# Zero-filling DMAs moved from SyncE's queue to ScalarE's, and four of a batch's 32 dispatch DMAs moved between the next batch's weightings

## The chip, the cores and the metric

One core of one Trainium2 chip runs the whole kernel in one launch. The metric is device time in microseconds (us), the median of several runs of the same program. Engines are named as in the profile: PE (matmul) and PEld (its weight loads), DVE (vector), ACT (scalar), POOL (GpSimd), SP (SyncE, which only issues DMAs). "ACTq", "SPq" and "POOLq" are the queues of instructions that an engine's sequencer carries out itself, the issuing of DMAs among them.

## The reference

One decoder layer in float32: B = 4 batches of S = 512 tokens, C = 256 channels.

```python
x = _layernorm(x + _L0_attn_ref(x, Wqkv, Wg, bg, Wp, bp))          # gated linear attention, 16 heads of 16
x = _layernorm(x + _L0_xattn_ref(x, ctx_1024, itok, ...))          # each token attends to 3 keys around its segment
x = _layernorm(x + _L0_ffn_ref(x, gate_w, gate_bias, Wg, Wu, Wd, Sg, Su, Sd))
...
qkv = (x @ Wqkv)...; gates = sigmoid(x @ Wg + bg)
q = elu(q * gates) + 1.0; k = elu(k * gates) + 1.0
kv = einsum('bhnd,bhne->bhde', k, v); out = einsum('bhnd,bhde->bhne', q, kv) / (q . sum(k) + 1e-08)
...
good = (k_idx <= q_seg) & (k_idx >= q_seg - LOOKBACK)              # LOOKBACK = 2
attn = softmax(where(good, (q_nope . k_nope + q_rope . k_rope) * scale, neg)); out = attn @ v @ w_out
...
rw = _route(x, gate_w, gate_bias)                                  # 8 of 64 experts for each token
expert_out = vmap(lambda gw_, uw_, dw_: _mlp(x, gw_, uw_, dw_))(Wg, Wu, Wd)
out = einsum('eth,te->th', expert_out, rw) + _mlp(x, Sg, Su, Sd)
```

## The kernel before

The program has two halves. The first takes the four batches through both attentions, the routing and the shared expert, in six **bodies** with three stages in flight: `body(c, a, b)` runs the input projections of batch c (`inputs`), the first attention of batch a (`first`) and the second attention, routing and dispatch of batch b (`second`). The six calls are (0, -, -), (1, 0, -), then a loop for (2, 1, 0) and (3, 2, 1), then (-, 3, 2), and `alone(3)`. This text counts them: the second body is (1, 0, -), the third (2, 1, 0), the fourth (3, 2, 1), the fifth (-, 3, 2). The second half, from about 500 us on, runs the routed experts over blocks of 128 rows, which are gathered by expert in a DRAM table, `rows` (the profile's `expert_rows`).

Each engine's program is an order written out by hand: its instructions run in that order, and semaphores tie the engines together. A tile t is 128 of a batch's 512 tokens. What the change and the steps below touch:

- **The zero fill.** `rows` needs padding at the head of each expert's region: one DMA from `pad` to 128 rows for each of 64 experts, with runs of 321 floats (10,272 KB). Two of the three accumulator tables in DRAM, `acc[1]` and `acc[2]`, have to be zeroed: two DMAs of 2,048 KB from `zero`. SP issues all three between `next_rest(1)` and its loop (L435 and L438). They count on `st_pad`, which is waited on only ahead of the second half.
- **SP's loop** starts with `next_x(b + 2)`: wait until the projections of batch b + 1 have been made, then load `xT` of batch b + 2 (L360), which PE reads in `project_in` (L570).
- **ACT in the third body** starts with `project_in(1, 3)`: `gate` and `vs` out of PE's banks (L1005, L1006), and later has, in this order, `project_in(2, 0)` and the `softmax` of batch 0 (`ex`, L1056). At the end of the second body stands `products_sum` (`wsum`, L992).
- **DVE in the third body**: the scores of batch 0 (L1314), in between `gated(1, 3)` (`qk`, L1260), which reads `gate`, then `maximum` (`lg`), then `softmax` (`den` from `ex`, `at`), then for each tile `weigh` (`p1`, L1349), `latents` (`cl`, L1357: the sum of DVE's `p1` and POOL's `p2`).
- **POOL in a body**: `weigh` of the four tiles (`p2` from `at`, L1786; the third and the fourth wait for `cl` of two tiles before), `keys`, `residual` (`xb`, L1743, which DVE's `x1p` waits for), `windows`, `norm1`, `norm2`, `gather`, `differences`, and last `dispatch`: for each tile and each of its 8 choices one indirect DMA that scatters 128 rows of `stg` to `rows` at the addresses of `slot` (L1795). A batch has 4 x 8 = 32 of them.

Of the kernel before, what the change touches and what calls it, by code (L numbers as in the profile page):

```python
# [36 lines left out]
P = 128  # L37
B, S, C = 4, 512, 256
NT = S // P
# [10 lines left out]
E, TOPK, NG, TOPG, GE = 64, 8, 8, 4, 8  # L50
# [3 lines left out]
XW = C + 1 + E  # L54
# [3 lines left out]
NACC = 3  # L58
# [8 lines left out]
CREDIT = 1  # L67
# [3 lines left out]
def decoder_layer(nc, a_in):  # L71
    ctx = ExitStack()
    with ctx:
        part = [ctx]

        def sb(name, shape, dt=F32):
            return part[-1].enter_context(nc.sbuf_tensor(name, shape, dt))

        def sem(name):
            return ctx.enter_context(nc.semaphore(name))  # L80

        def dram(name, shape, dt=F32):
            return nc.dram_tensor(name, shape, dt, kind="Internal").ap()
# [3 lines left out]
        rows = dram("expert_rows", (E * RG, XW))  # L87
        acc_all = dram("acc", (NACC * RA, C))
        acc = [acc_all[i * RA:(i + 1) * RA, :] for i in range(NACC)]
# [38 lines left out]
        zero = sb("zero", [P, 512])  # L128
        pad = sb("pad", [P, XW])
# [144 lines left out]
        ld_w0, ld_bg, ld_wc, ld_w1, ld_w2, ld_in, st_fill, st_pad, st_blk, ld_tab, w_ld, ld_x, gath, disp, disp2 = (  # L274
            sem(s) for s in ("ld_w0", "ld_bg", "ld_wc", "ld_w1", "ld_w2", "ld_in", "st_fill", "st_pad", "st_blk", "ld_tab", "w_ld", "ld_x", "gath", "disp", "disp2"))
# [7 lines left out]
        sm = {s: sem(s) for s in COUNTED + ["dv_chain", "po_own"]}  # L283
# [7 lines left out]
        def n(b, per, c):  # L291

            return b * per + (c + CREDIT)

        ALL, FIRST, REST = slice(0, NT), slice(0, NT // 2), slice(NT // 2, NT)
# [4 lines left out]
        def tiles(ts):  # L300
            return range(ts.start, ts.stop)
# [4 lines left out]
        def parts(c, a, b):  # L306


            def runner(batch):
                def run(step, *args):  # L310
                    if batch is not None:
                        step(batch, *args)
                return run

            return runner(c), runner(a), runner(b)
# [7 lines left out]
        def batches(eng, body):  # L323

            body(0, None, None)
            body(1, 0, None)
            with eng.Fori(0, B - 2) as b:
                body(b + 2, b + 1, b)
            body(None, B - 1, B - 2)
            body(None, None, B - 1)  # L330
# [19 lines left out]
        def _(sp):  # L350
# [73 lines left out]
            def sums(b):  # L424

                for t in range(NT):
# [5 lines left out]
            keys(0)  # L432
            next_rest(1)

            sp.dma_start(rows.rearrange("(e r) c -> r e c", e=E)[0:P],  # L435
                         pad[:].unsqueeze(1).broadcast_to([P, E, XW])).then_inc(st_pad, 16)
            for i in range(1, NACC):
                sp.dma_start(acc[i][0:B * S, :].rearrange("(t p) c -> p t c", p=P),  # L438
                             zero[:, 0:C].unsqueeze(1).broadcast_to([P, B * NT, C])).then_inc(st_pad, 16)
            with sp.Fori(0, B - 2) as b:  # L440
                next_x(b + 2)
                keys(b + 1)
# [522 lines left out]
        def _(act):  # L965
# [24 lines left out]
            def products_sum():  # L990
                act.wait_ge(sm["pe_set"], 5 + CREDIT)
                f(wsum[:], X2[0:LAT, 0:C], ACT.Copy).then_inc(sm["ac_set"], 1)  # L992
# [116 lines left out]
            def body(c, a, b):  # L1109
                if c is None and a is None:  # L1110
                    return alone(b)
                inputs, first, second = parts(c, a, b)
                setup = a is not None and b is None
                first(project_in, 3)
                first(exponent, 3)
                first(context)
                first(transpose_q)
                first(mean_key)
                first(attend)
                inputs(project_in, 0)  # L1120
                second(softmax)
                first(spread)
                inputs(project_in, 1)
                if setup:
                    products_qk()
                second(latents, 0)
                for k in range(KC):
                    first(normalize, k)
                if setup:
                    products_vo(0)  # L1130
                second(latents, 1)
                inputs(exponent, 0)
                second(latents, 2)
                inputs(exponent, 1)
                second(latents, 3)
                if setup:
                    products_vo(1)
                first(transpose_x1)
                second(transpose_x2, FIRST)
                first(query_latents)  # L1140
                first(hand_on)
                second(transpose_x2, REST)
                second(logits)
                second(shared_up, 0)
                inputs(project_in, 2)
                second(shared_down, 0)
                second(shared_up, 1)
                inputs(exponent, 2)
                second(shared_down, 1)
                second(shared_up, 2)  # L1150
                second(shared_down, 2)
                second(shared_up, 3)
                if setup:
                    products_sum()
                second(shared_down, 3)

            batches(act, body)

            quads = quads_of(act)
# [517 lines left out]
        def _(po):  # L1677
# [24 lines left out]
            def hold():  # L1702

                po.sem_inc(sm["held"], 1)
# [81 lines left out]
                g.tensor_tensor(p2[:, t % 2, :, :], at[:, t, 1, :].unsqueeze(2).broadcast_to([P, H2, LAT]),  # L1786
                                dj[:, t, 1, 0:LAT].unsqueeze(1).broadcast_to([P, H2, LAT]), ALU.mult).then_inc(sm["po_p2"], 1)

            def dispatch(b, ts=ALL, choices=range(TOPK)):
                po.wait_ge(sm["dv_stg"], n(b, NT, ts.stop))  # L1790
                po.wait_ge(sm["dv_slot"], n(b, NT, ts.stop))
                hold()
                for t in tiles(ts):
                    for i in choices:
                        g.indirect_dma_start(rows, bass.IndirectOffsetOnAxis(ap=slot[:, t, i:i + 1], axis=0), stg[:, t, :], None).then_inc(disp if t < NT // 2 else disp2, 16)  # L1795
# [12 lines left out]
                dispatch(b, FIRST, range(3, TOPK))  # L1808
                dispatch(b, REST)

            def body(c, a, b):
                _, first, second = parts(c, a, b)
                po.sem_clear(sm["po_own"])
                count[0] = 0
                if c is None and a is None:
                    return alone(b)
                for t in range(NT):
                    second(weigh, t)
                first(keys)
                first(residual)  # L1820
                first(windows)
                if b is None:
                    first(gather)
                first(norm1)
                second(norm2, FIRST)
                if b is not None:
                    first(gather)
                second(norm2, REST)
                first(differences)
                second(dispatch, ALL if c is not None else FIRST)  # L1830

            po.wait_ge(disp, 16)
            po.wait_ge(disp2, 16)
            po.wait_ge(ld_w1, 8 * 16)
            batches(po, body)

            quads = quads_of(po)
            po.wait_ge(sm["st_acc"], 16 * B * NT + CREDIT)
# [100 lines left out]
```

## Time and profile before

| | |
|---|---|
| three runs | 970.64, 972.27, 974.85 us (median 972.27) |
| profiled execution | 978.03 us, of which the span that the trace covers is 976.2 us |
| mean granted TensorE clock | 0.919 of full speed |
| busy: PE, PEld, DVE, ACT, POOL | 84%, 59%, 53%, 30%, 55% of the span |
| first half, second half | about 0 to 500 us, 500 to 976 us |

The busy shares are means over two halves with different limits. In a row of a timeline the number in square brackets is the time that the engine sat idle just before the instruction, and behind the arrow what ended it. A DMA's row on SPq or ACTq is the time that the issuing sequencer was held by it, not the time of the transfer. The profiled execution is 5.76 us longer than the median of the runs.

### The profile page before, as it was taken

To read this page: it belongs to the slowest core of one execution; us is meant where nothing else is said; L and a number is where in the kernel's file an instruction comes from. 1 tells how busy PE (TensorE), PEld (TensorE's weight loads), DVE (VectorE), ACT (ScalarE), POOL (GpSimd) and SP (SyncE) were. 2 spreads that over 40 slices of the span, in tenths; PEclk is the share of its full clock that TensorE was granted. 3 is DMA by queue.
4 is the path that set the end of the run, shared out by engine and by line. 5 is a ranking of instruction groups with operands and counts; after the bars stand their busy time and mean duration, and the time that the engine had idled before them with its cause. 6 is when DMAs were issued, how large, how long until landed. Compare 5 with 4: busy or idle time off the path is not lost.

```text
span 976.2 us, 16912 instructions
## 1 busy us (share of the span) xinstructions
PE 819.1 (84%) x3643; PEld 573.9 (59%) x3644; DVE 519.8 (53%) x2625; ACT 296.3 (30%) x763; POOL 535.8 (55%) x512
## 2 busy tenths in 40 slices
PE   5869789897989498577659999999999998999940
PEld 2544456555755475355437777777677775777730
DVE  2255775797579848965713343343334342434326
ACT  2332132213321211011124444444344442444413
POOL 1430086377737763853735666666466654565644
PEclk9979898998999699877779999999899998999985
DMA  8659712240313126720346789988789897688767
GB/s 240 159 158 270 243 33 76 75 159 34 101 45 140 54 66 248 244 95 27 131 128 110 139 187 214 222 195 201 178 181 209 179 196 174 131 181 172 119 155 251
DMA packets 109648, 149.38 MB, mean 153 GB/s; under 512 B 14304, under 2 KB 89033, under 8 KB 109417
## 3 DMA queue, kind: packets, MB, share of 16 engines
q1 hardware_dynamic: 78025, 102.36, 36.3%
q0 software_dynamic: 31008, 46.09, 24.4%
q10 hardware_dynamic: 576, 0.52, 0.2%
q8 instruction: 11, 0.18, 0.1%
q14 instruction: 28, 0.23, 0.1%
HBM read 83.94 MB, written 64.99 MB: 153 GB/s over the span
## 4 chain that ended last, share of the span: by engine, by line
PE 50%; DVE 17%; issue 14%; POOL 8%; DMA 5%; SPq 4%; ACT 1%; ACTq 0%; DVEq 0%; POOLq 0%
PE bank L900 16%; PE bank L920 13%; POOL expert_rows L1795 5%; PE bank L688 4%; DVE p L1314 3%; DMA xg<-expert_rows 3%; PE bank L893 3%; PE bank L913 3%; PE bank L570 3%; PE bank L679 2%; DVE cl L1357 1%; PE bank L629 1%; DVE g L1390 1%; DMA fc<-acc 1%; PE bank L705 1%
## 5 line engine op out<-in xcount | busy, mean ns | idle before, releaser
L1845 POOL DMA_INDIRECT acc<-ye,tw x164 | 255.8, 1560 | 184.6 <-ACT ye L1176 119.5
L900 PE MATMUL bank<-wgu,xgT 128*128 x672 | 216.4, 466 | 0.0
L1795 POOL DMA_INDIRECT expert_rows<-stg,slot x128 | 125.7, 982 | 96.6 <-DVE slot L1434 57.9
L920 PE MATMUL bank<-wd,hT 88*128 x656 | 158.5, 385 | 0.0
L900 PEld LDWEIGHTS bank<-wgu,xgT 128*128 128x128 f32 x672 | 123.3, 194 | 55.1 <-issue 3.0
L920 PEld LDWEIGHTS bank<-wd,hT 88*128 88x128 f32 x656 | 120.0, 193 | 13.7
L1625 DVE TENSOR_TENSOR hh<-sg,bank 128x176 f32<-128x176 f32 x166 | 56.0, 337 | 131.0 <-ACT sg L1169 131.0
L1630 DVE COPY hT<-bank 88x256 f32<-88x256 f32 x166 | 62.6, 415 | 106.1 <-PE bank L913 106.0
L1314 DVE CUSTOM_DVE_ANT_0 p<-bank,dj 128x128 f32<-128x128 f32 x496 | 106.4, 285 | 10.4 <-PE bank L658 10.3
L1169 ACT ACTIVATE sg<-bank 128x176 f32<-128x176 f32 x166 | 52.6, 317 | 170.5 <-PE bank L900 170.5
L1176 ACT ACTIVATE ye<-bank,tw 128x256 f32<-128x256 f32 x164 | 77.4, 473 | 72.2 <-PE bank L920 37.2
L570 PE MATMUL bank<-wcat,xT 128*128 128x512 f32 x128 | 63.9, 635 | 12.4 <-ACT wkc L975 6.4
L1786 POOL TENSOR_TENSOR p<-at,dj 128x1024 f32<-128x1024 f32 x16 | 36.1, 2269 | 65.7 <-DVE at L1342 58.2
L893 PE MATMUL bank<-ident,xg 128*128 128x128 f32 x336 | 53.4, 278 | 18.2 <-DMA xg<-expert_rows 18.0
L893 PEld LDWEIGHTS bank<-ident,xg 128*128 128x128 f32 x336 | 41.7, 142 | 43.7 <-DMA xg<-expert_rows 23.2
L688 PE MATMUL bank<-wo,cT 128*128 128x256 f32 x256 | 60.6, 391 | 2.7 <-issue 1.4
L1164 ACT ACTIVATE xgT<-bank 128x256 f32<-128x256 f32 x168 | 56.1, 381 | 17.2 <-PE bank L893 17.1
L658 PE MATMUL bank<-mabs,qcT 96*128 96x512 f32 x112 | 54.9, 616 | 5.1 <-DVE ac L1446 2.8
L688 PEld LDWEIGHTS bank<-wo,cT 128*128 128x128 f32 x256 | 49.1, 197 | 11.0 <-issue 3.0
L679 PE MATMUL bank<-ident,cl 128*128 128x128 f32 x128 | 22.9, 338 | 35.8 <-DVE cl L1357 34.3
L913 PE MATMUL bank<-ident,hh 128*88 128x128 f32 x332 | 51.1, 275 | 0.1
L570 PEld LDWEIGHTS bank<-wcat,xT 128*128 128x128 f32 x128 | 24.5, 206 | 41.9 <-issue 39.4
(247 smaller groups left out, 1076.1 us busy)
## 6 DMA issues: line engine op xcount, KB each, us to landing
xg<-expert_rows SPq DMA_DIRECT2D x170, 160.5 KB, 2.4
wgu<-in_wgu SPq DMA_DIRECT2D x48, 352.0 KB
expert_rows<-pad SPq DMA_DIRECT2D x1, 10272.0 KB, 44.5
wd<-in_wd SPq DMA_DIRECT2D x48, 176.0 KB
wgu<-in_wgu SPq DMA_DIRECT2D x1, 5632.0 KB
acc<-zero SPq DMA_DIRECT2D x2, 2048.0 KB, 34.6
key_table<-kcs SPq DMA_DIRECT2D x12, 256.0 KB
wd<-in_wd SPq DMA_DIRECT2D x1, 2816.0 KB
```

What stands on the lines that cost most here:

```text
L570: last = mm(bk[:, :], xT[:, k, t * P:(t + 1) * P], wcat[:, k, w0:w0 + 2 * C], start=(k == 0), stop=(bk is ab and k == KC - 1))
L688: mm(use[3][:, 0:C], cT[t % 2][:, i, :], wo2[:, i, :], start=(i == 0), stop=False)
L893: last = tr(bank[2 + u % 2][:, k * P:(k + 1) * P], xg[u][:, k * P:(k + 1) * P], ident[:])
L900: last = mm(bank[u % 2][:, 0:2 * I_R], xgT[u][:, k, :], wgu[:, place[u], k, :].rearrange("p o i -> p (o i)"), start=(k == 0), stop=(k == K ...
L913: last = tr(bank[4 + u % 2][0:IH, i * P:(i + 1) * P], hh[u % 2][:, i * IH:(i + 1) * IH], ident[:])
L920: last = mm(bank[6 + u % 2][:, 0:C], hT[u % 2][:, i, :], wd[:, place[u], i, :].rearrange("p o c -> p (o c)"), start=(i == 0), stop=(i == 1))
L1164: f(xgT[u][:], bank[2 + u % 2][:, 0:C].rearrange("p (k t) -> p k t", k=KC), ACT.Copy).then_inc(me["ac_xT"][u], 1)
L1176: f(ye[u][:], bank[6 + u % 2][:, 0:C], ACT.Copy, scale=tw[u][:, 1:2]).then_inc(me["ac_y"][u], 1)
L1314: last = v.tensor_tensor_reduce(out=out[:, g % 2, 2 * h + j, :], in0=(use or (X0, X1, X2, X3)[g])[:, h * KD:(h + 1) * KD], in1=dj[:, t, j, :],
L1630: v.tensor_copy(hT[u % 2][:], bank[4 + u % 2][0:IH, 0:2 * P].rearrange("p (i t) -> p i t", i=2)).then_inc(me["dv_hT"][u], 1)
L1795: g.indirect_dma_start(rows, bass.IndirectOffsetOnAxis(ap=slot[:, t, i:i + 1], axis=0), stg[:, t, :], None).then_inc(disp if t < NT // 2 e ...
L1845: g.indirect_dma_start(acc_all, bass.IndirectOffsetOnAxis(ap=tw[u][:, 0:1].bitcast(I32), axis=0), ye[u][:], None, compute_op=ALU.add).then ...
```

## The change

The three zero-filling DMAs leave SP's program. ACT issues them in its second body, behind `products_sum`, once `pad` and `zero` are set. On POOL, `dispatch` of a batch that is not one of the last issues 28 of its 32 DMAs in its own body, and the last four, choices 4 to 7 of tile 3, go into the next body: one behind each of that body's four weightings. The third body, (2, 1, 0), is taken out of POOL's loop, since no batch comes before it. `alone` is as it was.

```diff
-            sp.dma_start(rows.rearrange("(e r) c -> r e c", e=E)[0:P],
-                         pad[:].unsqueeze(1).broadcast_to([P, E, XW])).then_inc(st_pad, 16)
-            for i in range(1, NACC):
-                sp.dma_start(acc[i][0:B * S, :].rearrange("(t p) c -> p t c", p=P),
-                             zero[:, 0:C].unsqueeze(1).broadcast_to([P, B * NT, C])).then_inc(st_pad, 16)
             with sp.Fori(0, B - 2) as b:
                 next_x(b + 2)
...
                 if setup:
                     products_sum()
+                    clear_dram()
                 second(shared_down, 3)
+
+            def clear_dram():
+
+                act.wait_ge(sm["po_set"], 1 + CREDIT)
+                nc.scalar.dma_start(rows.rearrange("(e r) c -> r e c", e=E)[0:P],
+                                    pad[:].unsqueeze(1).broadcast_to([P, E, XW])).then_inc(st_pad, 16)
+                for i in range(1, NACC):
+                    nc.scalar.dma_start(acc[i][0:B * S, :].rearrange("(t p) c -> p t c", p=P),
+                                        zero[:, 0:C].unsqueeze(1).broadcast_to([P, B * NT, C])).then_inc(st_pad, 16)
...
-            def dispatch(b, ts=ALL, choices=range(TOPK)):
-                po.wait_ge(sm["dv_stg"], n(b, NT, ts.stop))
-                po.wait_ge(sm["dv_slot"], n(b, NT, ts.stop))
-                hold()
+            def dispatch(b, ts=ALL, choices=range(TOPK), waits=True):
+                if waits:
+                    po.wait_ge(sm["dv_stg"], n(b, NT, ts.stop))
+                    po.wait_ge(sm["dv_slot"], n(b, NT, ts.stop))
+                    hold()
...
+            HELD_BACK = range(TOPK - NT, TOPK)
+
+            def body(c, a, b, follows=True):
...
                 for t in range(NT):
                     second(weigh, t)
+                    if b is not None and follows:
+                        dispatch(b - 1, slice(NT - 1, NT), HELD_BACK[t:t + 1], t == 0)
...
-                second(dispatch, ALL if c is not None else FIRST)
+                if c is not None:
+                    second(dispatch, slice(0, NT - 1))
+                    second(dispatch, slice(NT - 1, NT), range(0, TOPK - NT))
+                else:
+                    second(dispatch, FIRST)
...
-            batches(po, body)
+            body(0, None, None)
+            body(1, 0, None)
+            body(2, 1, 0, False)
+            with po.Fori(0, B - 3) as b:
+                body(b + 3, b + 2, b + 1)
+            body(None, B - 1, B - 2)
+            body(None, None, B - 1)
```

On ACT, from the end of the second body into the third, before (the branch is the start of the loop; `eqk` and `gate` are work of `exponent` and `project_in`):

```order
L1010 ACTIVATE eqk<-qk 128x512
L1012 ACTIVATE eqk<-eqk,ln 128x512
L992 ACTIVATE wsum<-bank 64x256
L327 UNCONDITIONAL_BRANCH
L327 ISA
L1005 ACTIVATE gate<-bank 128x256
L1006 ACTIVATE vs<-bank 128x2x128
```

and of the changed kernel, whose line numbers are 5 lower here:

```order
L1005 ACTIVATE eqk<-qk 128x512
L1007 ACTIVATE eqk<-eqk,ln 128x512
L987 ACTIVATE wsum<-bank 64x256
L1156 DMA expert_rows<-pad 128x64x321
L1159 DMA acc<-zero 128x16x256 x2
L327 UNCONDITIONAL_BRANCH
L327 ISA
L1000 ACTIVATE gate<-bank 128x256
L1001 ACTIVATE vs<-bank 128x2x128
```

The three issues now stand between `wsum` and the `gate` of batch 1's last tile.

On SP, from `next_rest(1)` into the loop, before:

```order
L364 DMA ctxT<-in_ctxT 128x1024
L365 DMA seg<-in_seg 128x4
L366 DMA xb<-in_x 128x4x256
L435 DMA expert_rows<-pad 128x64x321
L438 DMA acc<-zero 128x16x256 x2
L440 UNCONDITIONAL_BRANCH
L440 ISA
L360 ISA
L360 DMA xT<-in_xT 128x1024
```

and of the changed kernel:

```order
L364 DMA ctxT<-in_ctxT 128x1024
L365 DMA seg<-in_seg 128x4
L366 DMA xb<-in_x 128x4x256
L435 UNCONDITIONAL_BRANCH
L435 ISA
L360 ISA
L360 DMA xT<-in_xT 128x1024
```

Nothing stands ahead of the load of `xT` any more but the loads of batch 1.

On POOL, from the end of the fourth body into the fifth, before (the `p` rows are the weightings, the `rtmp` rows the start of `keys`):

```order
L1767 TENSOR_TENSOR dj<-rtmp 128x8x32
L1795 DMA expert_rows<-stg,slot 139264x321 x32
L327 REGISTER_ALU
L327 COMPARE_AND_BRANCH
L1813 ISA
L1786 TENSOR_TENSOR p<-at,dj 128x1024 x4
L1713 TENSOR_TENSOR rtmp<-kraw,cos 128x4x32
```

and of the changed kernel:

```order
L1801 DMA expert_rows<-stg,slot 139264x321 x28
L1853 REGISTER_ALU
L1853 COMPARE_AND_BRANCH
L1822 ISA
L1791 TENSOR_TENSOR p<-at,dj 128x1024
L1801 DMA expert_rows<-stg,slot 139264x321
L1791 TENSOR_TENSOR p<-at,dj 128x1024
L1801 DMA expert_rows<-stg,slot 139264x321
L1791 TENSOR_TENSOR p<-at,dj 128x1024
L1801 DMA expert_rows<-stg,slot 139264x321
L1791 TENSOR_TENSOR p<-at,dj 128x1024
L1801 DMA expert_rows<-stg,slot 139264x321
```

Four of the 32 have moved from ahead of the weightings to between them, the last of them ahead of `keys`; the fourth body starts in the same way.

## Rows read from the trace of the kernel before

**Rows 1.** The page: the chain that ended last, by engine.

```profile
PE 50%; DVE 17%; issue 14%; POOL 8%; DMA 5%; SPq 4%; ACT 1%; ACTq 0%; DVEq 0%; POOLq 0%
```

**Rows 2.** SP's queue in order of time: start us, us held, line, transfer.

```profile
59.70 0.51 SPq L435 DMA_DIRECT2D expert_rows<-pad  x1
60.25 43.79 SPq L438 DMA_DIRECT2D acc<-zero  x2
104.51 4.76 SPq L360 DMA_DIRECT2D xT<-in_xT  x1
```

**Rows 3.** Line L438 alone: duration ns min/median/max; and xb's median landing.

```profile
L438 SPq DMA_DIRECT2D acc<-zero x2: 9298/21875/34452, 60.2 to 94.7; - x2
...
xb<-in_x SPq DMA_DIRECT2D x4, 512.0 KB, 5.5
```

**Rows 4.** PE in order of time, third body.

```profile
94.34 1.95 PE L553 MATMUL bank<-wkc,ctxT 128*128 128x128 f32 x16
...
116.35 3.75 PE L570 MATMUL bank<-wcat,xT 128*128 128x512 f32 x4 [5.01 <-DMA xT<-in_xT]
```

**Rows 5.** ACT in order of time, second into third body.

```profile
83.39 0.38 ACT L992 ACTIVATE wsum<-bank 64x256 f32<-64x256 f32 x1 [1.32 <-PE bank L541]
89.39 0.38 ACT L1005 ACTIVATE gate<-bank 128x256 f32<-128x256 f32 x1 [5.62 <-PE bank L574]
...
120.36 0.38 ACT L1005 ACTIVATE gate<-bank 128x256 f32<-128x256 f32 x1 [8.66 <-PE bank L574]
...
120.90 0.36 ACT L1056 ACTIVATE ex<-lg 128x192 f32<-128x192 f32 x1
```

**Rows 6.** DVE in order of time, third body.

```profile
91.96 0.68 DVE L1260 SCALAR_TENSOR_TENSOR qk<-gate,bank 128x512 f32<-128x512 f32 x1
...
115.65 0.55 DVE L1277 RECIPROCAL rec<-denq 128x64 f32<-128x64 f32 x1
121.30 0.37 DVE L1340 TENSOR_REDUCE den<-ex 128x64 f32<-128x192 f32 x1 [5.10 <-ACT ex L1056]
```

**Rows 7.** ACT in the fourth body: the same softmax of the next batch.

```profile
224.01 0.36 ACT L1056 ACTIVATE ex<-lg 128x192 f32<-128x192 f32 x1 [1.86 <-DVE lg L1335]
```

**Rows 8.** ACT's own queue, in `alone`, with no other transfer ahead.

```profile
481.33 0.40 ACTq L1107 DMA_DIRECT2D acc<-ac  x1
```

**Rows 9.** Stages: start:end, us, busy us (x) of PE, PEld, DVE, ACT, POOL, clock, DMA, GB/s.

```profile
111.30:116.40 5.10, 0.09 (x2) 0.08 (x1) 4.62 (x35) 0.31 (x1) 0.00 (x0) 0.78 0.63 235
116.40:121.00 4.60, 4.60 (x7) 1.83 (x8) 0.00 (x0) 0.64 (x3) 0.00 (x0) 0.50 0.00 0
```

**Rows 10.** POOL in order of time: end of a dispatch, the weightings, `xb`.

```profile
222.63 1.00 POOL L1795 DMA_INDIRECT expert_rows<-stg,slot  x1 [0.30 <-issue]
225.84 4.79 POOL L1786 TENSOR_TENSOR p<-at,dj 128x1024 f32<-128x1024 f32 x2 [2.21 <-DVE at L1342]
231.86 2.75 POOL L1786 TENSOR_TENSOR p<-at,dj 128x1024 f32<-128x1024 f32 x1 [1.23 <-DVE cl L1357]
...
242.26 2.35 POOL L1743 TENSOR_TENSOR xb<-xb,bp 128x1024 f32<-128x1024 f32 x1
...
327.65 4.79 POOL L1786 TENSOR_TENSOR p<-at,dj 128x1024 f32<-128x1024 f32 x2 [1.69 <-DVE at L1342]
```

**Rows 11.** POOL in `alone`: a dispatch DMA right behind weightings.

```profile
411.99 1.80 POOL L1795 DMA_INDIRECT expert_rows<-stg,slot  x1 [0.16 <-issue]
```

**Rows 12.** DVE in order of time, fourth body.

```profile
228.88 2.84 DVE L1357 TENSOR_TENSOR cl<-p 128x1024 f32<-128x1024 f32 x1 [1.26 <-POOL p L1786]
...
238.85 1.36 DVE L1357 TENSOR_TENSOR cl<-p 128x1024 f32<-128x1024 f32 x1
...
244.70 0.76 DVE L1288 TENSOR_TENSOR x1p<-bank,xb 128x256 f32<-128x256 f32 x2 [2.61 <-POOL xb L1743]
...
254.19 1.38 DVE L1300 TENSOR_SCALAR x1p<-x1p,mv,rs 128x256 f32<-128x256 f32 x4 [0.95 <-POOL rs L1773]
```

**Rows 13.** PE in order of time, fourth body: the transposes of the normalized `x1p`.

```profile
255.63 1.09 PE L636 MATMUL bank<-ident,x1p 128*128 128x128 f32 x8
```

More of the change, by code:

```diff
@@ L1809, in alone @@
                 dispatch(b, REST)
-            def body(c, a, b):
+            HELD_BACK = range(TOPK - NT, TOPK)
+            def body(c, a, b, follows=True):
                 _, first, second = parts(c, a, b)
```

## The prediction

> **What bounds the kernel now.** Start with the chain of work that ended last [rows 1]: half of it is PE, most of that in the second half, which the change doesn't touch and which can only start later or earlier as a block. So the question is when the first half ends. Its engines hand work to each other in a fixed order, and the place to look is where all of them wait: the start of the third body.
>
> Read SP's queue next [rows 2]. The padding's issue holds SP for 0.51 us, but the two issues of zeros behind it hold it for 43.79, until 104.04, and the load of `xT` for batch 2 stands behind them. Taken apart, the first zero issue took 34.45 us and the second 9.30 [rows 3]: an issue is held until the descriptors ahead of it have gone out. Then PE [rows 4]: at 111.34 it has nothing left but the projections of batch 2, and sits idle for 5.01 us until `xT` lands. ACT takes that projection's `gate` at 120.36 and only behind it, in its order, the softmax `ex` of batch 0 at 120.90 [rows 5]. DVE finished what it could at 115.65 + 0.55 = 116.20 and waits 5.10 us for that `ex` [rows 6]. One body later `xT` is there in time, and the same `ex` starts 224.01, released by DVE's own `lg` [rows 7]. So the stall is about 5 us, once.
>
> **The change, part by part.**
>
> *SP is freed: -5.1 us.* `xT` of batch 2 is then issued when its buffer is free, which is when PE has projected batch 1's last tile, ahead of the `context` of 94.34 [rows 4] and so at least 17 us before PE wants it, and DVE's wait of 5.10 us [rows 6] goes. What comes next there is DVE's own chain, as in the fourth body.
>
> *ACT takes over the three issues.* They stand behind `wsum`, which ends at 83.39 + 0.38 = 83.77, and ahead of the `gate` of batch 1's last tile, which starts at 89.39 [rows 5]. ACT's sequencer takes its instructions in order, so whatever holds the issue holds `gate`, and all of ACT's work of the third body. The trace has no issue of a large transfer on ACT's queue, so the hold needs bounds. The lowest is three issues at what one costs with nothing ahead, 0.40 us each [rows 8]: 1.2 us, inside the 5.62 us that ACT idles before `gate` [rows 5]. The highest is what SP paid for the same three in the same order: 104.04 - 59.70 = 44.3 us [rows 2], with 2 us on top, since the load of `xT`, 512 KB, now runs beside the padding's 10,272 KB (a twentieth of about 40 us). I take SP's row: same instructions, same transfers, a sequencer that does the same job. From it I subtract some of the 5.5 us in which `xb`, issued just ahead on SP, was still landing [rows 3]: 38.8 if all of it, 41.6 with half. With the 2 us for `xT` the hold is 43.6, say 44 us, with ends at 39 and 46.
>
> So ACT comes to `gate` at 83.77 + 44 = 127.8. PE is stopped by then: its next work after the queries at hand is `context` (94.34 in [rows 4]), which waits for all four tiles of `vs`, written by ACT right behind `gate`. DVE does the scores that it has banks for and stops at `gated(1, 3)`, which ran at 91.96 [rows 6] and now runs at 127.8 + 0.38 = 128.2. From there on the third body is what it was, 128.2 - 91.96 = +36.2 us later (+31 to +38.5). POOL, with nothing to do there, and SP move along. Is `xT` still in time? Should SP's issue also have to wait until ACT's three are taken, it would go out at 128 and land 12 us later (116.35 - 104.51 = 11.8 before, behind the zeros [rows 2, 4]), and PE asks for it at 111.34 + 36.2 = 147.5: covered by 7 us either way.
>
> A rule of the Trainium skill speaks to this place. The rows show that issuing held SP for 44.3 us [rows 2]. "DMA: Bandwidth & Descriptors", section "Issuing engines are not separate DMA queues", says that starting DMAs from another engine saves only the time in which the sequencer starts them, and that this is usually small beside the transfer. By that rule the move would cost ACT almost nothing and the sum would lack the +36.2; by the row it is 44 us of ACT's time. I go by the row, and keep the other as a rival.
>
> *The clock: +1 us.* The granted clock falls within PE's 5.01 us of idling (a mean of 0.78 there) and is 0.50 of full speed, that is the 1.2 GHz level instead of 2.4, for the 4.6 us of work behind it [rows 9]. Behind 33 us of idling it will be at the low level too. PE restarts with `context` at the moment at which DVE restarts, where before `context` came 94.34 - 91.96 = 2.4 us after it, so most is covered. Bounds: 0, and half of 4.6 us = 2.3.
>
> *Four dispatch DMAs before the weightings go: nothing.* That is 4 x (1.00 + 0.30) = 5.2 us off POOL's queue ahead of `weigh` in the fourth body and in the fifth. But the last of 32 ends at 223.63, and `weigh` starts at 225.84, released by DVE's `at`, 2.21 us later; in the fifth body the wait is 1.69 [rows 10]. POOL is already early, and being earlier gains nothing. Were that cover gone, at most those 5.2 us a body would count.
>
> *Four dispatch DMAs between the weightings: +8 us.* They come after `weigh` has started, and ahead of `keys` and `xb`. POOL's idle times between weightings, 1.23 us twice (the row at 231.86 and one more like it [rows 10]), are filled. Cost in a body: 4 x 1.30 = 5.2 less 2.46 gives 2.7; at the price of a dispatch right behind a weighting, 1.80 + 0.16 [rows 11], 7.8 less 2.46 gives 5.4. I take 4.0. Does it count? `xb` ends at 242.26 + 2.35 = 244.61, and DVE's `x1p` at 244.70 has waited 2.61 us for exactly that [rows 12]. From `x1p` the moments, POOL's `rs` and the normalized `x1p` follow, which ends at 254.19 + 1.38 = 255.57, and PE takes it at 255.63 [rows 12, 13]. There is no slack to hide in, so 4.0 us in the fourth body and, in the same order, in the fifth: 8.0, with ends at 5.4 and 10.8.
>
> **The sum.** -5.1 + 36.2 + 1 + 0 + 8 = +40.1 us. The profiled execution would go from 978.0 to 1018.1. It lies 5.8 us above the median of the runs, so for the median 972.3 + 40.1 = 1012.4; I say 1012.
>
> **The rivals.**
>
> *The interleaving is free.* ACT is held as above, but the DMAs between the weightings cost nothing. For it: a weighting on POOL and a sum on DVE slow each other, `cl` takes 2.84 us beside one and 1.36 where they are apart [rows 12], and a DMA between them pulls them apart; `cl` of tile 1 could even be ready earlier. Against it: `xb`, not `cl`, is what DVE waits for. 1012.4 - 8 = 1004.4.
>
> *ACT is not held, and the kernel is not slower.* Place: the three issues behind `wsum`. ACT's queue takes all of them at its small price, 1.2 us [rows 8], in the 5.62 us of idling before `gate`. This is the skill's rule from above, as a mechanism of this kernel. Then -5.1 + 8 = +2.9: 975.2, no measurable change; with a free interleaving too, 967.2. For it: nothing else uses ACT's queue at that time, and the padding alone was taken in 0.51 us. Against it: the second and third issue on SP, 34.45 and 9.30. It decides if the hold ends by 89.39, `gate`'s old start; DVE gets to it at 91.96, and with a hold of more than about 13 us the stall exceeds the 5.1 us regained even where the interleaving is free.
>
> *Worse than the sum.* The hold at 46 us (+38.2), the clock at its bound and dispatches at 1.96 us each: 38.2 - 5.1 + 2.3 + 10.8 = 46.2, so 1018.5, and more if the low clock outlasts the 4.6 us.
>
> **How the numbers follow.** A measurement of this kernel can tell about 0.5%, 5 us, from no change. Chances: the forecast 0.57 (about 1006 to 1018), free interleaving 0.20, ACT not held 0.13, worse 0.10. The range reaches from the free interleaving with a hold at its low end, about 999, to the bad case with a little on top, 1022; it leaves out the 0.13 and the tails. Slower by over 0.5%: 0.87. Not held means within 0.5% (0.08) or, with free interleaving, faster (0.05).
>
> **What would show it.** In the changed trace: on ACT's queue three issues from about 84 us, the second held for 30 to 36 us, the third for about 9, and ACT's `gate` behind them at 125 to 130; PE and DVE idle for over 30 us before that; SP's `xT` at about 91 us; no wait for `xT` on PE, and DVE's `den` released without the 5.10 us; in the fourth and the fifth body a dispatch of 1.0 to 1.8 us behind each weighting, `xb` 3 to 5 us later against the first weighting, and `x1p` later by the same; the second half as long as before. The prediction is wrong if `gate` starts before 100 us, if the stall that goes is not `xT`'s, or if something between the fourth body and 500 us takes the delay back.

## The result, and the profile after

The changed kernel takes 1006.61 us (median of 4 runs, 996.22 to 1010.48) against 971.45 for the kernel before on the same chip (4 runs). The ratio is 1.0329, with a 95% interval of 1.0282 to 1.0375: about 32 us slower on 972, where the sum said 40 and the forecast 1012. The two medians, of only four runs each, lie 35.2 us apart; a repeat with more runs (e1) has 31.8. The profiled execution of the changed kernel is the fastest of the four (996.22, span 994.4), so differences between its trace and the one before are read by stretches and not by its span: from the first load of `xg` to the end it took 463.4 us, all other profiles of this study between 469.5 and 475.7.

ScalarE's timeline behind `wsum`, kernel after (start us, us, engine, line, operation, out<-in; in brackets the idle time before it and what ended it):

```profile
84.21 0.38 ACT L987 ACTIVATE wsum<-bank 64x256 f32<-64x256 f32 x1 [1.33 <-PE bank L536]
84.22 0.45 ACTq L1156 DMA_DIRECT2D expert_rows<-pad  x1
84.71 37.40 ACTq L1159 DMA_DIRECT2D acc<-zero  x2
122.32 0.38 ACT L1000 ACTIVATE gate<-bank 128x256 f32<-128x256 f32 x1 [37.73 <-issue]
```

The three issues stand where the order put them, and `gate` of batch 1's last tile, at 89.39 before [rows 5], comes at 122.32: ACT was idle for 37.73 us, and what ended that was no other engine ("issue"). In the page's chain of the work that ended last, ACTq rose from 0% [rows 1] to 4%. The two zeros issues apart, from the view of their line (duration in ns: shortest, median, longest):

```profile
L1159 ACTq DMA_DIRECT2D acc<-zero x2: 9197/18684/28170, 84.7 to 112.9; - x2
```

The zeros behind the padding held ACT 28.2 us, the zeros behind those 9.2. On SP the two took 34.5 and 9.3 [rows 3].

What stood behind `gate`, first on PE, DVE and SP, from their timelines:

```profile
123.03 3.78 PE L548 MATMUL bank<-wkc,ctxT 128*128 128x128 f32 x16 [27.70 <-ACT vs L1001]
142.17 1.96 PE L565 MATMUL bank<-wcat,xT 128*128 128x512 f32 x4
```

```profile
122.92 0.69 DVE L1265 SCALAR_TENSOR_TENSOR qk<-gate,bank 128x512 f32<-128x512 f32 x1 [30.05 <-ACT gate L1000]
```

```profile
92.13 0.35 SPq L360 DMA_DIRECT2D xT<-in_xT  x1
```

PE waited 27.70 us for ACT's `vs` and DVE 30.05 us for `gate`. DVE's `qk` moved from 91.96 [rows 6] to 122.92, by 31.0 us. `xT` goes out at 92.13 instead of 104.51 [rows 2], and PE's projection of batch 2 at 142.17 no longer waits for it. DVE's `den`, which had waited 5.10 us [rows 6], starts at 147.20 with no idle time before it.

POOL's weightings in the fourth body, kernel after:

```profile
251.06 2.93 POOL L1791 TENSOR_TENSOR p<-at,dj 128x1024 f32<-128x1024 f32 x1 [7.34 <-DVE at L1347]
254.15 2.05 POOL L1801 DMA_INDIRECT expert_rows<-stg,slot  x1 [0.16 <-issue]
256.23 2.00 POOL L1791 TENSOR_TENSOR p<-at,dj 128x1024 f32<-128x1024 f32 x1
258.38 2.04 POOL L1801 DMA_INDIRECT expert_rows<-stg,slot  x1 [0.15 <-issue]
...
266.63 0.99 POOL L1801 DMA_INDIRECT expert_rows<-stg,slot  x1 [0.16 <-issue]
267.65 0.46 POOL L1718 TENSOR_TENSOR rtmp<-kraw,cos 128x128 f32<-128x128 f32 x1
...
270.25 2.35 POOL L1748 TENSOR_TENSOR xb<-xb,bp 128x1024 f32<-128x1024 f32 x1
...
279.80 0.23 POOL L1777 TENSOR_SCALAR rs<-mv 128x4 f32<-128x4 f32 x1 [1.16 <-DVE mv L1257]
```

POOL's wait for `at` grew from 2.21 us [rows 10] to 7.34: the shorter dispatch ahead of it gained only waiting. `xb` starts 19.19 us behind the first weighting instead of 16.42 (242.26 - 225.84 [rows 10]), `rs` 28.74 instead of 26.43. (`rs` is the scale of the layer norm, which POOL makes from DVE's moments `mv`; the normalized `x1p` waits for it.)

### The profile page after: what moved, and what is told of

Same layout as the page of the kernel before. It is cut to its first block, busy times and chain, and to the rows that moved or that the text cites. A ratio compares the mean times of both kernels' runs of the same rounds, so it can differ in the third digit from the quotient of the medians.

```text
span 994.4 us, 16896 instructions
## 1 busy us (share of the span) xinstructions
PE 814.2 (82%) x3643; PEld 570.7 (57%) x3644; DVE 515.4 (52%) x2625; ACT 296.7 (30%) x763; POOL 538.3 (54%) x512
## 4 chain that ended last, share of the span: by engine, by line
PE 46%; DVE 16%; POOL 13%; issue 10%; DMA 5%; ACTq 4%; SPq 3%; ACT 1%; DVEq 0%; POOLq 0%
PE bank L895 16%; PE bank L915 12%; POOL expert_rows L1801 8%; ACTq L1159 4%; PE bank L683 3%; PE bank L888 3%; DVE p L1319 3%; PE bank L908 3%; PE bank L565 3%; DMA xg<-expert_rows 3%; POOL p L1791 2%; DMA acc<-ye,tw 2%; DVE g L1395 1%; PE bank L674 1%; DMA fc<-acc 1%
## 5 line engine op out<-in xcount | busy, mean ns | idle before, releaser
L1801 POOL DMA_INDIRECT expert_rows<-stg,slot x128 | 131.9, 1030 | 94.1 <-DVE slot L1439 56.5
L915 PE MATMUL bank<-wd,hT 88*128 x656 | 155.2, 379 | 0.0
L915 PEld LDWEIGHTS bank<-wd,hT 88*128 88x128 f32 x656 | 118.0, 190 | 12.9
L1791 POOL TENSOR_TENSOR p<-at,dj 128x1024 f32<-128x1024 f32 x16 | 35.2, 2204 | 96.4 <-DVE at L1347 93.7
L711 PE MATMUL bank<-sgu,x2T 128*128 128x352 f32 x128 | 48.7, 531 | 0.0
## 6 DMA issues: line engine op xcount, KB each, us to landing
expert_rows<-pad ACTq DMA_DIRECT2D x1, 10272.0 KB, 38.3
```

Of the source, the lines that this page charges most:

```text
L915: last = mm(bank[6 + u % 2][:, 0:C], hT[u % 2][:, i, :], wd[:, place[u], i, :].rearrange("p o c -> p (o c)"), start=(i == 0), stop=(i == 1))
```

## The experiments

Ratios are to the kernel before on the same chip, with a 95% interval.

| kernel | median us | ratio |
|---|---|---|
| e1 the changed kernel again | 1005.4 | 1.0334 (1.0302 to 1.0366) |
| e2 fill on ACT alone | 1000.63 | 1.0276 (1.0243 to 1.031) |
| e3 interleaving alone | 978.85 | 1.0054 (1.0032 to 1.0076) |
| e4 the kernel before again | 970.91 | 0.9973 (0.995 to 0.9996) |
| e5 on ACT, zeros first | 971.53 | 0.996 (0.9935 to 0.9985) |
| e6 on SP behind `xT` | 970.68 | 0.9953 (0.9928 to 0.9977) |
| e7 held dispatches behind `xb` | 979.8 | 1.0048 (1.0021 to 1.0075) |
| e8 fill on POOL's queue | 967.63 | 0.9922 (0.9894 to 0.9949) |
| e9 changed kernel, zeros first | 976.39 | 1.0043 (1.0019 to 1.0068) |
| e10 padding alone on ACT | 968.28 | 0.9961 (0.9941 to 0.9981) |
| e11 as e8 | 966.42 | 0.9951 (0.9924 to 0.9978) |
| e12 two held instead of four | 973.31 | 1.0022 (0.9997 to 1.0047) |

The kernel before ran beside each group at 973.61, 975.41 and 971.13 us (e1 to e4, e5 to e8, e9 to e12). The totals in the expectations were counted from about 971 us, so the ratios decide. e4 shows how far to trust them: the same kernel again came out 0.3% below itself, with an interval that leaves out 1. Effects of 0.4 to 0.5% stand only a little above that, and rest on several kernels that agree and on their traces.

### Taking the change apart: e1 to e4

e1 is the changed kernel as it stands, e4 the kernel before, profiled again. e2 and e3 take one part of the change each:

```
 e2   ...
      sp:    - dma(rows <- pad); dma(acc[1] <- zero); dma(acc[2] <- zero)
      act:     products_sum()
             + clear_dram()
 e3   pool:    second(weigh, t)
             + dispatch(b - 1, slice(NT - 1, NT), HELD_BACK[t:t + 1], t == 0)
      ...
```

> The changed kernel once more, as it is. In its first profile the first half ended 28 us later than before (the last dispatch at 527.5 against 499.1), while the four runs had a median 35 us above the kernel before, so some 7 us are not accounted for. Theory: the first half is 28 us later in every execution, give or take 2 us, and the rest is the second half, whose number of late gathers differs from run to run in both kernels. Then this profile shows the hold of ScalarE's second and third issue at 37 to 38 us again, and the median lies between 999 and 1010. Rival: the hold itself varies with the speed of the padding's transfer; then this profile shows a hold that differs by 3 us or more from 37.4, and the time differs by as much.

> The zero fill on ScalarE's queue as in the change, the dispatches as before. Theory: the hold of ScalarE makes nearly all of the loss. The third body is 31 us later at the vector engine's gated tile and regains 5 us of the wait for xT, so the first half ends 25 us later, and the median is 25 us above before, 996 (993 to 1001). Rival, that the interleaved dispatches make the larger share of what is above that: this one at 996 and the change 8 to 10 us above it. Rival, that the unaccounted 7 us come from where the zero fill runs: this one at 1003 or above.

> The four dispatches between the weightings as in the change, the zero fill on SyncE as before. Theory: xb comes 2.8 us later against the first weighting in the fourth and in the fifth body, of which 2.3 and 1.0 us reach the end of the first half: 3 us slower, 975 (973 to 977). Rival, the sum of the prediction: 8 us, 979 to 980. Rival, that the decontention of weightings and sums makes it free: 971, no change. In every case POOL's wait for the vector engine's softmax in the fourth and fifth body grows by 5 us, so that the earlier end of the dispatches is worth nothing.

> The kernel before, as it is, for a second profile of it. Theory: the first half ends within 2 us of 499.1 (the last dispatch), the two issues of zeros hold SyncE for 40 to 45 us, and the waits of TensorE for gathered rows in the second half differ from the 18 us of the first profile by several us, as the whole time does. Rival: the second half is the same to 2 us, and what differs between executions is the transfer of the padding in the first half.

The parts add up: 2.76% and 0.54% make 3.30%, the whole is 3.3%. So the fill on ACT, its hold less the regained wait for `xT`, is five sixths of the loss. Three of the expectations missed in part: e1's hold was 36.4 us, not 37 to 38; e2 is 27 us above the kernel before, 2 more than its theory; and e3 lies at 5.2 us, between its theory of 3 and the prediction's 8. e4 (970.91 us) shows how far one kernel's executions differ at this place: SP's zeros were held 41.61 us instead of 43.79, and PE's wait for `xT` was 3.45 us instead of 5.01. The wait that the change removes is worth 1.5 to 5.0 us, over the profiles in which the fill stands on SP ahead of `xT`.

### What holds ACT: the order of the queue (e5, e9, e10)

e5 is e2 with the padding last; e9 does the same in the changed kernel.

```
-  dma(rows <- pad); dma(acc[1] <- zero); dma(acc[2] <- zero)     # on ACT
+  dma(acc[1] <- zero); dma(acc[2] <- zero); dma(rows <- pad)
```

> The kernel before with the three issues on ScalarE's queue at the changed kernel's place, but with the padding last (zeros, zeros, padding), and the dispatches as before. Theory A: an issue is held only until the descriptors ahead of it have gone out, so the last issue's own transfer is never waited for. The zeros issues held SP 9.3 us (zeros behind zeros) and 34.5 us (zeros behind the 10,272 KB of padding), so with the padding last ACT pays about 0.5 us for the first zeros and 8 to 16 us for the other two: gate at about 95 to 101 instead of 121.8 with the padding first; DVE's qk 5 to 9 us later than before, less the 3 to 5 us of xT's wait; total 971 to 978. Theory B: the sequencer is held for the whole amount of data whatever the order, 36 us as before: gate at about 121, total about 1000.

> The changed kernel with one thing turned round: on ScalarE's queue the two zeros issues stand ahead of the padding. Theory A: what ACT pays is what lies ahead of its last issue in its queue, and the two parts of the change add up. With zeros first ACT was held 8.5 us instead of 37.4, so the changed kernel loses about 28 of its 33 us and keeps the interleaving's 4 to 5: gate at about 93, third body's weighting at about 119, total 974 to 979, that is 0 to 5 us above before. Rival B: the interleaving costs more or less once the third body isn't late (its cost hangs on the delay): total under 970 or over 982.

ACT's timeline in e5, and its page's row of the padding (KB, us from issue to landing):

```profile
84.05 2.62 ACTq L1157 DMA_DIRECT2D acc<-zero  x2
86.70 6.04 ACTq L1159 DMA_DIRECT2D expert_rows<-pad  x1
92.95 0.38 ACT L1000 ACTIVATE gate<-bank 128x256 f32<-128x256 f32 x1 [8.53 <-issue]
```

```profile
expert_rows<-pad ACTq DMA_DIRECT2D x1, 10272.0 KB, 51.9
```

Same three transfers, same engine, same place: the three issues hold ACT for 8.7 us instead of 36.9 (e2), though the padding takes 51.9 us to land. What ACT pays is what lies ahead of its last issue in its own queue, not the amount issued. Theory A held, with `gate` at 92.95 even ahead of its 95 to 101, and DVE hardly notices (`qk` waits 0.86 us for `gate`). The same order in the changed kernel takes it from 1.033 to 1.0043: the interleaving's share is left, as expected.

The landings say more than the expectations did. In all nine profiles with the zeros behind the padding on SP or ACT, the last zeros issue ended within 0.8 us of the padding's landing: at 122.11 against 84.22 + 38.3 = 122.5 in the changed kernel, at 104.04 against 59.70 + 44.5 = 104.2 before. So there the hold was as long as the padding's transfer. What exactly the issue waits for inside its queue, no trace shows.

e10 leaves only the padding on ACT and puts the zeros on SP behind `xT`.

```
   sp:  next_x(2)                          # ahead of the loop, which is peeled
   sp:  dma(acc[1] <- zero); dma(acc[2] <- zero)
   act: products_sum(); dma(rows <- pad)
```

> Only the padding (10,272 KB) on ScalarE's queue, at the changed kernel's place; the zeros on SP, behind the load of xT for batch 2; dispatches as before. Theory A: an issue costs its engine nothing for its own transfer, however large, if nothing is ahead of it in the queue: the padding takes ACT 0.45 us, gate runs at about 89 to 90 as before, and SP is held about 2 us by its second zeros; xT's wait gone; total 966 to 971. Rival B: ACT is held for the padding's own transfer, 28 us or more: gate at 115 or later, total over 985. Rival C: the load of xT, beside the padding on another queue, lands so late that PE waits for it again: total 971 to 976.

```profile
84.38 0.45 ACTq L1162 DMA_DIRECT2D expert_rows<-pad  x1
90.37 0.38 ACT L1006 ACTIVATE gate<-bank 128x256 f32<-128x256 f32 x1 [5.62 <-PE bank L575]
```

10,272 KB for 0.45 us of ACT's time; `gate` is released by PE as before. Theory A held for ACT and missed for SP: its two zeros took 11.78 us, not 2, beside the padding that was under way on the other queue; with nothing beside them, the same two had held ACT for 2.62 us in e5. So traffic on another queue probably enters the price too, though no run separates it from the change of engine. Nothing waited for SP there.

### Where else the fill can stand (e6, e8, e11)

e6 moves one line on SP and writes the loop out; e8 and e11 put the three issues on POOL's queue behind its second body.

```
 e6   sp:  next_x(1); keys(0); next_rest(1)
    +      next_x(2)
           fill
    -      loop b: next_x(b+2); keys(b+1); ...
    +      keys(1); next_rest(2); sums(0); next_x(3); ...
 e8   pool: body(1, 0, None)
    +       fill
            loop b: body(b+2, b+1, b)
```

> The kernel before with one line moved: on SP the load of xT for batch 2 goes ahead of the padding and the zeros, which stay on SP. Theory A: the only thing the fill cost was the wait for xT behind it, 3.1 to 5.0 us in the profiles; it goes, and the 44 us for which SP is held by the zeros delay nothing else, since SP's next work (the keys of batch 1) is due only in the third body's second half. xT issued at about 91 and no wait of PE for it; fourth body's weighting 3 to 5 us earlier; total 966 to 969. Rival B: the load of the other inputs of batch 2 or the keys, now behind the fill until about 135, come late and take the gain back: a new DMA wait in the third body, total 971 or more. Rival C: xT's load, once it runs, is as slow as before and the stall of DVE was another's: no change, 971.

> The kernel before with padding and zeros issued by POOL on its own queue behind its second body, where it idles 54 us (68.4 to 122.7) before the first weighting; dispatches as before. Theory A: the price of the fill is the hold of the engine that issues it, 37 to 44 us, so on an engine with 54 us of slack it costs nothing: POOL free at about 106 to 113, weighting at 118 to 119 released by at; SP's xT at about 91, PE's wait for it gone; total 966 to 969. Rival B: POOL's queue writes its descriptors by software and is held longer than 50 us: the third body's weighting, and all behind it, late by the excess; total over 975. Rival C: POOL's later indirect DMAs of the same queue wait for the fill's transfers: gather or dispatch in the third body late.

> The kernel with the fill on POOL's queue once more, unchanged, beside the two others that free SP. If its 0.9922 was the kernel's and not the sample's, the ratio lies again between 0.989 and 0.996 and its third body has no wait for xT; if POOL's queue has no advantage over SP behind xT (0.9953), the two intervals overlap and the ratio may be up to 0.997.

SP's queue in e6:

```profile
92.47 0.33 SPq L360 DMA_DIRECT2D xT<-in_xT  x1
92.84 0.43 SPq L436 DMA_DIRECT2D expert_rows<-pad  x1
93.32 40.05 SPq L439 DMA_DIRECT2D acc<-zero  x2
```

SP is still held for 40.05 us, and the kernel is 0.5% faster than before: nobody stands behind it now. POOL in e8:

```profile
67.98 2.90 POOL L1832 DMA_DIRECT2D expert_rows<-pad  x1
70.89 2.32 POOL L1835 DMA_DIRECT2D acc<-zero  x2
117.14 4.79 POOL L1781 TENSOR_TENSOR p<-at,dj 128x1024 f32<-128x1024 f32 x2 [43.93 <-DVE at L1337]
```

The total is theory A's, but both theories were wrong on the hold: it wasn't 37 to 44 us, nor over 50, but 5.2, with the zeros behind the padding at 2.32 us for two. "Perfetto Trace Analysis" of the Trainium skill, section "DMA Instruction — SWDGE (GPSIMD)", says that for this engine the shown end of a DMA is that of writing its descriptors, not of the movement. The trace agrees: the padding landed 42.8 us after its issue while POOL was free after 2.90. The two runs of this kernel, 0.9922 and 0.9951, have the lowest ratios here; but the intervals of e6 (0.9953) and e10 (0.9961) overlap with them, so which of the three is best stays open.

### What the interleaving costs (e7, e12)

e7 issues the four held-back dispatches behind `xb`; e12 holds back only two and puts them behind the second and third weighting.

```
 e3   weigh 0, d, weigh 1, d, weigh 2, d, weigh 3, d, keys, xb, windows, rs
 e7   weigh 0,    weigh 1,    weigh 2,    weigh 3,    keys, xb, d d d d, windows, rs
 e12  weigh 0,    weigh 1, d, weigh 2, d, weigh 3,    keys, xb, windows, rs
```

> The kernel before with the four dispatches held back as in the change, but all four issued behind xb (behind the step residual) instead of between the weightings; the fill stays on SP. Theory A: the interleaving costs because it stands ahead of xb, for which DVE waits; behind xb the four dispatches fall into POOL's wait before rs, so xb starts as long after the first weighting as before (17.4 us ahead of 16.4 counted from the weighting's start), and the total is that of before, within 3 us. Rival B: the cost comes from the dispatches being taken off the queue at the body's end or from their transfers, wherever they stand: total still 4 to 6 us above before, as with the interleaving (1.0054). In either case the shorter dispatch at the body's end gains nothing: POOL's wait for at is again about 7 us.

> The kernel before with only two dispatches held back, behind the second and the third weighting, where POOL idles 1.23 us each; the fill stays on SP. Theory A: the cost in a body is what the dispatches take beyond POOL's idle time, and it is paid at rs: two of about 2.0 us each behind a weighting less 2.46 us of idling, so xb 1 to 2 us later against the first weighting (17.4 to 18.4 after its start against 16.41), rs up to 1 us later; total 971 to 975. Rival B: four dispatches cost 4 to 5 us and each has the same share: rs 1.2 and 0.7 us later in the two bodies. Rival C: the dispatches in POOL's idle time let the keys run apart from DVE's sums (2.6 us instead of 4.6), and xb comes earlier than before: rs earlier, total under 971.

e7's theory A fell: `xb` starts 16.41 us behind the first weighting again, yet the total is that of e3. POOL's fourth body in e7:

```profile
240.82 2.36 POOL L1743 TENSOR_TENSOR xb<-xb,bp 128x1024 f32<-128x1024 f32 x1
243.33 1.00 POOL L1796 DMA_INDIRECT expert_rows<-stg,slot  x1
...
253.05 0.23 POOL L1772 TENSOR_SCALAR rs<-mv 128x4 f32<-128x4 f32 x1 [0.22 <-POOL msk L1737]
```

`rs` is now released by POOL's own `msk`, the end of `windows`, instead of DVE's `mv`: the four DMAs pushed `windows` past the moment at which DVE has its moments ready. POOL idles ahead of `rs` for 1.5 us in the fourth and 2.3 us in the fifth body (e6), and 5.2 us of dispatches went in. (`rs` was late by 2.2 and 1.5 us, less than the difference: some steps of `windows` took 0.2 us there instead of 1.2.) So the slack is in neither place, and what counts is `rs`. Its start behind the first weighting, and the time from there to the first dispatch of the body, in the fourth and the fifth body:

| profile | to `rs`, us | `rs` to dispatch, us | router matmuls, us |
|---|---|---|---|
| before | 26.43, 26.71 | 33.24, 32.99 | 1.90, 1.90 |
| e6 | 26.30, 26.68 | 33.21, 32.98 | 1.90, 1.90 |
| after | 28.74, 28.13 | 33.17, 32.55 | 1.90, 1.90 |
| e1 | 28.74, 28.12 | 34.55, 34.53 | 3.52, 2.38 |
| e3 | 28.75, 28.13 | 33.76, 36.21 | 2.64, 3.52 |
| e9 | 28.74, 28.10 | 33.17, 34.55 | 2.33, 2.78 |
| e7 | 28.64, 28.16 | 32.71, 34.54 | 1.90, 2.73 |
| e12 | 26.59, 26.37 | 33.20, 32.40 | 2.35, 1.90 |

With four held back, `rs` is 2.3 and 1.4 us late against the profile before, nearly alike in all five profiles and in both places. (Without any held back it varies more, 25.97 to 26.48 and 25.86 to 26.73.) A second share differs from one execution to the next: up to 3.2 us between `rs` and the dispatch. Its place is the router's matmuls and those behind them. In the fifth body, first of e3 and then of e4 (PE; then windows over the router's matmuls, where the column behind POOL's count is the granted clock; then DVE's next steps):

```profile
371.49 3.52 PE L705 MATMUL bank<-gwT,x2T 128*128 128x64 f32 x16
374.80 5.43 PE L668 MATMUL bank<-mabs,qcT 96*128 96x512 f32 x6
380.03 3.22 PE L716 MATMUL bank<-sgu,x2T 128*128 128x352 f32 x8
```

```profile
368.64 1.90 PE L705 MATMUL bank<-gwT,x2T 128*128 128x64 f32 x16
370.37 2.79 PE L668 MATMUL bank<-mabs,qcT 96*128 96x512 f32 x6
373.00 2.53 PE L716 MATMUL bank<-sgu,x2T 128*128 128x352 f32 x8
```

```profile
371.50:375.10 3.60, 3.60 (x18) 3.60 (x18) 0.18 (x2) 0.38 (x1) 3.52 (x6) 0.50 0.00 0
```

```profile
368.60:370.60 2.00, 2.00 (x19) 2.00 (x18) 0.39 (x2) 0.38 (x1) 1.92 (x4) 1.00 0.00 0
```

```profile
375.59 0.47 DVE L1385 TENSOR_SCALAR s_<-el 128x256 f32<-128x256 f32 x1 [3.91 <-ACT el L1072]
...
383.85 0.52 DVE L1438 SCALAR_TENSOR_TENSOR sh<-sth,bank 128x352 f32<-128x352 f32 x1 [2.98 <-ACT sth L1078]
```

```profile
371.12 0.77 DVE L1385 TENSOR_SCALAR s_<-el 128x256 f32<-128x256 f32 x1 [2.13 <-ACT el L1072]
...
383.06 0.52 DVE L1438 SCALAR_TENSOR_TENSOR sh<-sth,bank 128x352 f32<-128x352 f32 x1 [0.64 <-ACT sth L1078]
```

In e3 these 16 matmuls ran at a granted clock of 0.50, the 1.2 GHz level, and DVE waited 3.91 us for the logits; in e4 at full clock, and the fall came later (0.85 and 0.72 from 375 to 383 us), beside DVE's selection. That put DVE's first step on the logits 1.3 us later behind `rs` (17.21 against 15.95). The larger part of the 3.2 us came next: at the same low clock the scores and the shared expert took 5.43 and 3.22 us instead of 2.79 and 2.53, and DVE waited 2.98 us for ACT's `sth`, where in e4 such waits came to 0.64. In the fifth bodies of e1, e7 and e9 that wait is 2.1 to 2.7 us. In the fifth body the router's matmuls were slow in 4 of the 5 profiles with four held back, and in 1 of the 9 others. Why the clock falls there was not tried, so that the held-back dispatches cause it is not shown.

In e12 `xb` starts 17.03 us behind the first weighting, a little under theory A's 17.4 to 18.4; `rs` moves by +0.2 and -0.3 us, and the total can't be told from before. That is theory A at its low end, and against rival B's 1.2 and 0.7: two DMAs fit into POOL's two idle times, four don't.

## Why the prediction came out as it did

**The mechanism of the hold was right, its size was not.** ACT's sequencer held by its zeros issues, `gate` late, PE and DVE idle behind it: each stands in the trace, in the predicted order. The sizes fell short of the signs given: the first zeros issue took 28.2 us (30 to 36 were said), `gate` came at 122.32 (125 to 130), PE idled for 27.70 (over 30), `xb` was 2.8 us late (3 to 5). The rival with ACT not held is out. The rule behind that rival, in "DMA: Bandwidth & Descriptors" of the Trainium skill, section "Issuing engines are not separate DMA queues", is that the transfers run on the same engines whoever starts them, and that the time saved on a sequencer is usually small. On the first the trace agrees in so far as the padding landed in similar times, 38.3 us from ACT, 40.8 from SP (e6), 42.8 from POOL (e8). On the second it depends on the place in the queue: the issue cost ACT 0.45 us for the padding alone (e10), but 37.4 us for the two behind it.

**SP freed, -5.1: right.** DVE's `qk` is 31.0 us late, POOL's first weighting 25.9 (122.73 to 148.63), so 5.1 came back between them. It was the high end, though, of what that wait is in other executions.

**The hold, 44 us: 37.9 measured** (84.22 to the last issue's end at 122.11), below my lower end of 39. The step that failed is the transfer of SP's price to ACT: I took off half of the 5.5 us of `xb` and added 2 for `xT`. SP's price in that one execution was high (in other profiles of the same order its two zeros took 40.4 to 43.2 us), and in its queue stood the loads of batch 1. Behind one load, in e6, SP paid 40.05; ACT, behind none, 36.4 to 37.4. No run has the fill on SP with nothing ahead, so whether the loads make all of that difference, or SP's queue is slower here for another reason, stays open. With all of `xb` off and nothing added for `xT`, which ran beside the fill on the other queue, the working would have given 38.8; 37.9 and, in e1, 36.9 were measured. The shift of DVE's `qk` is +31.0, not +36.2.

**The clock, +1: nothing.** `context` ran at the low level (granted clock 0.50 from 123.0 to 126.8 us), 3.78 us for 16 matmuls instead of 1.95 [rows 4], but DVE was busy meanwhile: from `qk` to the weighting the time is 25.7 us, what it was without the wait for `xT` (30.8 - 5.1).

**Dispatches before the weightings, 0: right.** The wait for `at` took all of it, 7.34 and 6.69 us.

**Dispatches between them, +8: about +5.3.** Here I followed `xb`, which is 2.8 us late and not 4.0, since `keys`, behind the last of them, takes 2.6 us instead of 4.6 with no sum of DVE's beside it. And `xb` isn't the last word: DVE has 0.5 us (fourth body) and 1.4 us (fifth) of slack between `xb` and `rs`. That leaves 2.3 + 1.4 = 3.7. The time from `rs` to the dispatch adds the rest, on average over the five profiles with four held back 0.2 us in the fourth and 1.5 us in the fifth body; in e3 that is the lower clock, and e1, e7 and e9 show the same slow matmuls and wait for `sth`. That is 5.4 by steps and 5.2 by e3's ratio. So the second step that failed is "there is no slack to hide in": `x1p` waits for `xb`, as the prediction said, but what `xb` loses does not reach `rs` whole.

**The sum again.** 31.0 - 5.1 + 0 + 0 + 3.7 + 1.7 = 31.3 us, against 32 by the ratio. It joins one trace with means over several. Followed through single traces, the second half begins (first load of `xg`) at 502.77 before, at 530.99 in the changed kernel, whose own profile has none of the 1.7, and at 532.42 in e1: 28.2 and 29.7 us later. The 2 to 4 us from there to the ratio are put down to no step; the profiled execution before took 978.03 us against a median of 972, which makes these differences small. The prediction's 40.1 was high by its two sizes, 5.2 us on the hold and some 2.7 on the interleaving, and by the 1 us for the clock behind the hold. The total lies nearest to the rival with a free interleaving, 1004.4, and for another reason than that rival gave: the interleaving isn't free (e3, e7, e9), the hold is shorter. That 1006.61 lies just inside the forecast's band of about 1006 to 1018 is luck of the sample: e1's median is 1005.4, and the ratio on 971.45 gives 1003.4.

## What to carry to other kernels

Price a DMA issue by what is already in its engine's queue, not by its own size, and put it where nobody waits behind it: the same fill made the kernel 27 us slower in the wrong order on ACT (e2), and 0.5 to 0.8% faster on SP one load later (e6) or on POOL in an idle stretch (e8, e11). In a row of issues on a busy engine, the largest goes last. Before putting work into an engine's gap, follow the chain beyond the first consumer: here the gap ahead of `rs` was smaller than the four dispatches, wherever they stood. And look at the granted clock on that chain too: in four of the five profiles with the gap filled, the router's matmuls ran slow.

## What was not expected of the hardware

The same two zeros issues behind 10,272 KB of padding held their engine for 37.4 us on ACT, 40.05 on SP (with one load ahead, e6) and 2.32 on POOL (e8). What lands when follows the order in the queue too: the padding took 51.9 us to land behind the zeros on ACT (e5), 38.3 ahead of them, and 30.6 with the zeros on SP (e10).
